# Rank search followed in every partition, residual added by accumulated transposes, in a pre-norm linear attention and mixture-of-depths kernel

## The diff under test

- The count's operands change places: a 128x128 matrix of ones is the stationary side and `reach` (with a 17th column of ones) the moving one, so that all 128 partitions hold the 17 counts. `rise_lanes`, `move_lanes` and `start_lanes` go, with the tables that they need; `climb_lanes`, a VectorE instruction with an accumulated sum, takes their place, and `reach_lanes` subtracts what was found so far.
- `back` and its fold go; the second product of y is a transpose of hT that accumulates in the same bank. bo and a 1 are added to hT as the bias of ScalarE's copies, and a -1 is taken off again in the statistics and in `y_gamma`.
- The orders on all engines and the use of the banks are new.

```diff
-            def rise_lanes(s, i):                     # ScalarE (sets 0 to 2), VectorE (set 3)
-                act.wait_ge(count_full[s], i + 1)
-                nc.scalar.activation(rise[row:row + LANES, part, l]..., counts_of(s, i)..., ACT.Sign, bias=0.5 - KEEP)
-            def step_tables(n):                       # twice, 8 instructions each
-                for i, step in enumerate(STEPS):
-                    last = nc.scalar.mul(rise_by[at:at + LANES, n, part, :], ones16[at:at + LANES, :], ...)
-            rank_rows()                               # 10 instructions of ScalarE
...
+            def climb_lanes(s, i):                    # VectorE
+                dve.wait_ge(count_full[s], i + 1)
+                nc.vector.scalar_tensor_tensor(out=climbed[:, s], in0=counts_of(s, i), scalar=KEEP - 0.5,
+                                               in1=climb[:, s, row_of(i)], op0=ALU.is_gt, op1=ALU.mult,
+                                               accum_out=found_after(s, i)).then_inc(found_set[s], 1)
...
             def reach_lanes(s, i):
-                dve.wait_ge(lanes_full[s], i + 1)
-                nc.vector.tensor_tensor(reach[:, c, :]..., key..., lanes_of(s, i)..., ALU.is_ge)
+                    dve.wait_ge(found_set[s], i)
+                    ins = nc.vector.scalar_tensor_tensor(out=o, in0=key, scalar=found_before(s, i), in1=above,
+                                                         op0=ALU.subtract, op1=ALU.is_ge)
...
             def count_lanes(s, i):
-                        last = nc.tensor.matmul(counts_of(s, i)[:, b - b0:b - b0 + 1], reach[:, T * b + t, :],
-                                                ones16[:, 0:1], start=(t == 0), stop=(t == T - 1))
+                    last = nc.tensor.matmul(counts_of(s, i), ones16[:], reach[:, T * b + t, :], start=(t == 0),
+                                            stop=(t == T - 1))
-            def move_lanes(s, i):
-                if part == 1:
-                    nc.tensor.matmul(lanes_of(s, i), rise_by[:, k, 0, :], rise[:, 0, l], start=True, stop=False)
-                last = nc.tensor.matmul(lanes_of(s, i), rise_by[0:row + 2 * LANES, k, part, :], ...)
...
             def y_half(u):
                 for t in range(TH):
                     o = y[:, t * P:(t + 1) * P]
-                    nc.tensor.matmul(o, qT[:, u, t * P:(t + 1) * P], M_sb[:, b], start=True, stop=False)
-                    last = nc.tensor.matmul(o, hT[:, u, t * P:(t + 1) * P], back[:], start=False, stop=True)
+                    nc.tensor.matmul(o, hT[:, u, t * P:(t + 1) * P], ident[:], is_transpose=True, start=True, stop=False)
+                    last = nc.tensor.matmul(o, qT[:, u, t * P:(t + 1) * P], M_sb[:, b], start=False, stop=True)
...
             def copy_hT(u):
-                nc.scalar.copy(hT[:, u], bank_of(("h", u))).then_inc(hT_done, 1)
+                nc.scalar.activation(hT[:, u], bank_of(("h", u)), ACT.Identity, bias=lift[:, 0:1]).then_inc(hT_done, 1)
...
+            def lift_by_bo():                         # VectorE, once, ahead of the fold of Wq and Wk
+                nc.vector.tensor_scalar(lift_mean[:], o, 1.0, 1.0 / D, ALU.add, ALU.mult)
+                nc.vector.tensor_scalar(lift[:], o, 1.0, None, ALU.add)
+                nc.vector.tensor_scalar(off_lift[:], ident[:], lift_mean[:, 0:1], None, ALU.subtract)
...
 # VectorE's end
-            drop(2)
-            rise_lanes(3, 7)
-            merge(4)
-            ties(3)
-            merge(5)
-            drop(3)
+            drop(2)
+            drop(3)
+            merge(4)
+            merge(5)
             merge(6)
             merge(7)
```

More of the change, by code:

```diff
@@ L25 @@
 BIAS_ROW = 32
-SLOTS = tuple((n // 4, 32 * (n % 4)) for n in range(UPPER)) + ((2, 0), (2, 32))
 BELOW = 2048
@@ L102, in preln_linear_attention_mod_ffn @@
         fraction, low_key = sb("fraction", [P, B * T]), sb("low_key", [P, B * T])
[L103 to L109, removed]
+        reach = sb("reach", [P, B * T, LANES + 1], BF16)
+        lane_no = sb("lane_no", [P, LANES])
+        lanes = sb("lanes", [P, len(STEPS), LANES])
+        climb = sb("climb", [P, B, len(STEPS) + 2, LANES + 1])
+        climbed = sb("climbed", [P, B, LANES + 1])
         over, over_sum = sb("over", [P, B * T], BF16), sb("over_sum", [P, B], BF16)
@@ L176, in preln_linear_attention_mod_ffn @@
         low_set = [sem(f"low_set{s}") for s in range(len(RANK_SETS))]
-        lanes_full = [sem(f"lanes_full{s}") for s in range(len(RANK_SETS))]
         reach_done = [sem(f"reach_done{s}") for s in range(len(RANK_SETS))]
         count_full = [sem(f"count_full{s}") for s in range(len(RANK_SETS))]
-        rise_done = [sem(f"rise_done{s}") for s in range(len(RANK_SETS))]
+        found_set = [sem(f"found_set{s}") for s in range(len(RANK_SETS))]
         tie_set, tie_full, drop_done = sem("tie_set"), sem("tie_full"), sem("drop_done")
@@ L283, in sum3_set, with batch_of, row_of, found_before @@
             return sum3_dve if SUM_BY[u] == "D" else sum3_act, by.index(u) + 1 if SUM_BY[u] == "D" else 2 * by.index(u) + 2
[L285 to L297, removed]
+        def batch_of(s):
+            b = RANK_SETS[s][0]
+            return b, slice(T * b, T * b + T)
+        def row_of(i):
+            return i + (i >= UPPER)
+        def found_before(s, i):
+            return climb[:, s, row_of(i), LANES:LANES + 1]
+        def found_after(s, i):
+            return climb[:, s, row_of(i) + 1, LANES:LANES + 1]
         def counts_of(s, i):
-            b0, nb, _, _ = of_set(s)
-            a = 2 * LANES * B + B * i
-            return bank_of(("r", s))[0:LANES, a:a + nb]
+            a = (LANES + 1) * i
+            return bank_of(("r", s))[:, a:a + LANES + 1]
         def ties_of(s):
-            b0, nb, _, _ = of_set(s)
-            a = 2 * LANES * B + B * len(STEPS)
-            return bank_of(("r", s))[:, a:a + T * nb]
+            a = (LANES + 1) * len(STEPS)
+            return bank_of(("r", s))[:, a:a + T]
         block = ctx.enter_context(nc.Block())
@@ L390, in rank_masks, with rank_lanes @@
                                         pattern=[[1, P]], channel_multiplier=-1).then_inc(rank_set, 1)
[L392 to L399, removed]
+            def rank_lanes():
+                nc.gpsimd.iota(lane_no[:], pattern=[[1, LANES]], base=0, channel_multiplier=0,
+                               allow_small_or_imprecise_dtypes=True)
+                nc.gpsimd.memset(reach[:, :, LANES:LANES + 1], 1.0)
+                link(nc.gpsimd.memset(climb[:], 0.0))
+                for i, step in enumerate(STEPS):
+                    last = nc.gpsimd.memset(climb[:, :, row_of(i), 1:LANES], step)
+                link(last)
+                for i0, i1 in ((0, UPPER), (UPPER, len(STEPS))):
+                    last = nc.gpsimd.tensor_tensor(lanes[:, i0:i1], lane_no[:].unsqueeze(1).to_broadcast([P, i1 - i0, LANES]),
+                                                   climb[:, 0, row_of(i0):row_of(i1 - 1) + 1, 1:2]
+                                                   .to_broadcast([P, i1 - i0, LANES]), ALU.mult)
+                last.then_inc(climb_set, 1)
             def first_roots(h):
@@ L495, in _ @@
             first_masks()
-            rank_counts()
+            value_masks()
+            rank_lanes()
             first_roots(0)
@@ L525, in _ @@
             roots3(3)
+            roots2(5)
+            gains3(0)
+            roots3(4)
+            shifts3(1)
             gains3(1)
-            roots2(5)
-            roots3(4)
-            gelu_sum(0)
-            shifts3(1)
             roots2(6)
@@ L534, in _ @@
             shifts3(2)
-            gelu_sum(2)
             roots3(6)
             shifts3(3)
+            gelu_sum(0)
             roots3(7)
-            shifts3(4)
-            gelu_sum(4)
-            gelu_sum(6)
-            gains3(2)
-            gelu_sum(5)
-            gains3(3)
-            gains3(4)
-            gelu_sum(1)
-            gelu_sum(3)
-            gelu_sum(7)
+            gains3(2)
+            gains3(3)
+            gelu_sum(5)
+            gelu_sum(6)
+            gelu_sum(1)
+            gains3(4)
+            gelu_sum(2)
+            gelu_sum(7)
+            gelu_sum(4)
+            gelu_sum(3)
+            shifts3(4)
         @block.scalar
@@ L741, in _ @@
             exp_q_half(4)
+            ln_norms(1)
+            exp_q_half(5)
+            seed_norms(1)
+            ln_norms(2)
+            square_seed(1)
+            seed_norms(2)
+            square_seed(2)
+            copy_hT(7)
             exp_k_half(6)
-            ln_norms(2)
-            exp_q_half(5)
-            seed_norms(2)
             y_stats(0)
-            square_seed(2)
+            exp_k_half(7)
+            square_k(6)
             copy_wz()
-            exp_q_half(6)
-            exp_k_half(7)
+            y_stats(1)
@@ L751, in _ @@
+            square_k(7)
             copy_hk(1)
-            step_tables(1)
-            square_k(6)
-            y_stats(1)
```

(323 more changed lines are left out.)

443 lines of the change are left out of this document (156 added, 287 removed), and 19 rows, old and new, of the table BANK_USES.

## The computation

```python
# x: (4, 1024, 128)
h = layernorm(x)
q, k, v = h @ Wq + bq, h @ Wk + bk, h @ Wv + bv         # 16 heads of 8
q, k = elu(q) + 1, elu(k) + 1
k = k / sqrt(sum(k * k) + 1e-6)                          # per head
out = (q k^T v per head) @ Wo + bo
x = x + layernorm(h + out) * gamma + beta                # the attention block's input is h
n = layernorm(x)
s = n @ w_router                                         # (4, 1024)
top = indices of the 768 largest s of each batch
f = n; f[top] = gelu(n[top] @ w_block)                   # all others keep n
x = x + f
```

## Where the time went without the edit

| | before |
|---|---|
| median of 3 runs | 88.51 us (88.40 to 88.62) |
| span of the profiled execution | 86.4 us |
| TensorE busy / weight loads | 76.8 / 64.5 us |
| VectorE busy | 74.3 us |
| ScalarE busy | 72.3 us |
| GpSimd busy | 55.4 us |

### One profiled run, no edit

One profiled execution on the slowest core, in us unless ns is written; L12 is line 12 of the kernel. 1 busy time (PEld: TensorE's weight loads), 2 busy tenths in 40 slices (PEclk: granted clock), 3 DMA queues, 4 the chain that ended last, 5 costly groups with the idle time before them and its releaser, 6 DMA issues.

```text
span 86.4 us, 2431 instructions
## 1 busy us (share of the span) xinstructions
PE 76.8 (89%) x791; PEld 64.5 (75%) x791; DVE 74.3 (86%) x255; ACT 72.3 (84%) x253; POOL 55.4 (64%) x108
## 2 busy tenths in 40 slices
PE   4999978999999999999989999999999999977300
PEld 1357635959797998899979999898888888856200
DVE  4369999999999999899895998998979887999970
ACT  5284799999999999998995999767799878799940
POOL 5879686098980837359998898987866994030000
PEclk9999999999999999999999999999999985555555
DMA  0988967930899949400493000070070299949984
GB/s 6 286 249 268 379 238 222 404 106 11 93 141 124 131 50 145 56 0 0 54 145 44 0 8 0 1 124 0 11 119 2 42 175 181 191 117 196 337 313 163
DMA packets 9793, 11.09 MB, mean 128 GB/s; under 512 B 947, under 2 KB 6454, under 8 KB 9782
## 3 DMA queue, kind: packets, MB, share of 16 engines
q0 software_dynamic: 5312, 4.20, 36.3%
q1 hardware_dynamic: 4032, 6.49, 21.9%
q10 hardware_dynamic: 438, 0.26, 1.0%
HBM read 4.66 MB, written 2.10 MB: 78 GB/s over the span
## 4 chain that ended last, share of the span: by engine, by line
ACT 41%; PE 29%; POOL 16%; issue 5%; DVE 4%; DVEq 1%; ACTq 0%; POOLq 0%
ACT norm_sb L697 8%; PE bank L1418 7%; POOL r L445 6%; PE bank L1267 6%; ACT rise_by L678 6%; PE bank L1399 6%; ACT exp_k L596 5%; POOL r L461 5%; ACT k_sb L600 4%; ACT exp_q L592 4%; ACT norm_sb L578 4%; ACT hT L588 3%; PE bank L1431 3%; ACT norm_sb L628 3%; POOL xb_sb L429 2%
## 5 line engine op out<-in xcount | busy, mean ns | idle before, releaser
L697 ACT ACTIVATE norm_sb<-xb_sb,shift,gain 128x128 f32<-128x128 f32 x32 | 13.2, 481 | 0.1
L1376 PE MATMUL bank<-M_sb,qT 128*128 128x128 f32 x64 | 12.5, 277 | 0.0
L1377 PE MATMUL bank<-back,hT 128*128 128x128 f32 x64 | 12.4, 275 | 0.0
L483 POOL DMA_DIRECT2D x_sb<-xb_sb x8 | 7.7, 1298 | 4.7 <-ACT x_sb L652 4.7
L1418 PE MATMUL bank<-ones,reach 128*16 128x1 bf16 x256 | 9.9, 164 | 0.3
L955 DVE SCALAR_TENSOR_TENSOR xb_sb<-bank,r,xb_sb 128x128 f32<-128x128 f32 x32 | 9.0, 342 | 1.3 <-issue 1.3
L652 ACT ACTIVATE x_sb<-bank,r 128x128 f32<-128x128 f32 x32 | 9.6, 369 | 0.2
L1376 PEld LDWEIGHTS bank<-M_sb,qT 128*128 128x128 f32 x64 | 9.7, 192 | 0.0
L628 ACT ACTIVATE norm_sb<-bank 128x128 f32<-128x128 f32 x32 | 8.5, 287 | 1.5 <-PE bank L1377 1.3
L1377 PEld LDWEIGHTS bank<-back,hT 128*128 128x128 f32 x64 | 9.7, 192 | 0.0
L1399 PE MATMUL bank<-wz_c,hT 128*128 128x129 f32 x64 | 9.7, 286 | 0.0
(11 more groups left out here) (151 smaller groups left out, 214.3 us busy)
## 6 DMA issues: line engine op xcount, KB each, us to landing
xb_sb<-in_L_attn_x_dram SPq DMA_DIRECT2D x4, 512.0 KB, 5.0
xb_sb<-beta_sb POOLq DMA_DIRECT2D x4, 512.0 KB, 6.5
x_sb<-xb_sb POOLq DMA_DIRECT2D x8, 256.0 KB, 4.7
x_sb<-in_L_attn_x_dram SPq DMA_DIRECT2D x7, 256.0 KB, 5.8
out_dram<-x_sb SPq DMA_DIRECT2D x7, 256.0 KB, 2.1
x_sb<-in_L_attn_x_dram SPq DMA_DIRECT2D x2, 128.0 KB, 2.7
out_dram<-x_sb SPq DMA_DIRECT2D x1, 128.0 KB, 1.9
out_dram<-x_sb ACTq DMA_DIRECT2D x1, 128.0 KB, 1.9
```

Source lines behind the costliest of these rows:

```text
L697: last = nc.scalar.activation(norm_sb[:, t], xb_sb[:, t], ACT.Identity, bias=shift3[:, t:t + 1], scale=gain3[:, t:t + 1])
L1376: nc.tensor.matmul(o, qT[:, u, t * P:(t + 1) * P], M_sb[:, b], start=True, stop=False)
L1377: last = nc.tensor.matmul(o, hT[:, u, t * P:(t + 1) * P], back[:], start=False, stop=True)
```

## Forecast, written ahead of the run

The prediction saw no single limit before the change, VectorE and ScalarE both being full in stretches, and VectorE as the limit after it. With at most 2 us of savings coming out, 88.5 - 1.9 = 86.6 us, range 84.5 to 88.9.

## On the chip

Run time went up by 2.6%.

The changed kernel takes 91.02 us (median, 90.83 to 92.51), the one before 88.56 us beside it: ratio 1.0262, 95% interval 1.0226 to 1.0298. By that ratio it is 2.3 us slower, where 1.9 us faster was forecast. The run of 92.51 us fell in a slower state and is left out of the ratio.

The account below looks back on a forecast made before the run.

Parts of the forecast that it names:

- VectorE pays and becomes the limit: VectorE, idle for 5.8 us between 10 and 82 us, takes 3.8 us more work and becomes the limit.
- The size of its new work: On VectorE, 32 climbs of 17 columns at about 0.16 us, 5 us, less some 1.2 us: 3.8 us more.
- 1.2 us of rises gone: VectorE loses eight rises in the rank part, some 1.2 us, taken off the climbs' 5 us.
- ScalarE gives up about 10 us: ScalarE loses step tables (4.9 us) and signs of the counts (4.1 us busy, 2.6 us waiting): about 10 us.
- TensorE gives up about 7.5 us: TensorE loses the `move_lanes` matmuls, about 4 us, and half of the second y product, about 3.5 us.
- the counts with full-width ones cost it little: On TensorE, full-width ones as stationary side cost no more than the old counts; seven small matmuls take 0.33 us.
- the last of the four rank sets comes home earlier: A rank step loses one hop between engines, bringing set 3 home earlier, but four merges stand behind its drop.
- The step that failed: With VectorE as the limit, at most 2 us of savings elsewhere can come out; 1.9 us was taken off.
- the large savings: Savings on engines other than VectorE: about 10 us of ScalarE's time, about 4 and 3.5 us of TensorE's.
- VectorE's 5.8 us of idle time: VectorE's idle time between 10 and 82 us in the kernel before, set against 3.8 us more work.
- The strongest way to the other side: A VectorE climb takes 0.28 us instead of 0.16, adding 3.8 us: 90.4 us; chance of slower 0.21.

## Afterwards

### Why the prediction was wrong

The main cause of the 2.3 us is an order on GpSimd that the change brought along, not the new way of the rank search. Two additions of beta, accumulating transfers that GpSimd issues, were put ahead of the shifts that ScalarE needs for its two normalised halves. With these shifts put back ahead of them, and nothing else, the changed kernel took 88.82 us beside 88.82 us of the kernel before (ratio 1.0001, 0.9979 to 1.0023).

- That VectorE pays and becomes the limit: right. It was busy for 76.4 us (74.3 before) and nearly without a pause from 30 to 80 us. In the changed kernel with the shifts put back and one late transfer of the end issued earlier, doing each of the 32 climbs twice, 3.0 us of stream, made the kernel 2.5 us longer.
- The size of its new work, forecast at 3.8 us: about right in sum, wrong in its terms. The 32 climbs took 0.09 us each to the next instruction, 3.0 us where 5.0 were taken, but the 24 reaches that now subtract a scalar went from 0.20 to 0.26 us, 1.4 us that were not seen. With 1.2 us of rises gone that makes an estimate of 3.2 us. VectorE's whole busy time rose by 2.1 us; the rest is not accounted for.
- That ScalarE gives up about 10 us: right, its busy time fell by 10.7 us. That TensorE gives up about 7.5 us and the counts with full-width ones cost it little: roughly right. Its busy time fell by 5.7 us, and eight counts took 0.39 us at half clock, 0.34 before.
- That the last of the four rank sets comes home earlier: right. Its last counts started at 79.21 us, 79.71 before, though the first M matrix came 2.9 us late; with the shifts put back they started at 77.11 us.
- **The step that failed** is the sum's last one, that of the large savings "at most 2 us can come out", with 1.9 us taken off. It treated the new orders as neutral: it counted VectorE's 5.8 us of idle time as free to be filled, and priced no new wait. The traces show that of the 5.3 us of it between 30 and 78 us 4.2 us were indeed filled, and that new gaps came in its place: 3.1 us more up to 30 us (2.2 of them between 20 and 30), and 1.4 us more between 78 us and VectorE's last instruction. Most of the first is the shifts' wait: GpSimd issued the two transfers from 16.43 to 19.81 us, ScalarE stood idle until 20.53, and as its instructions run in order, the seeds of the key norms behind it came at 22.08 instead of 18.81 us and the first M matrix at 30.98 instead of 28.08.
- Two new orders made that wait. In the kernel before, the first of these normalisations started no earlier (20.61 us), but the seeds stood ahead of it on ScalarE; the change put them behind it. Mending the order on GpSimd was enough; leaving it and putting only the seeds ahead was not tried, so it is open whether that would have done as well. Both orders stood in the code of the change, and the price of the transfers in the trace of the kernel before, where GpSimd spent 1.55 to 1.77 us on each issue of this kind.
- The second gap, 1.82 us ahead of the fourth merge, was one accumulating transfer issued last of eight. With it issued earlier, and the shifts mended, the kernel took 87.88 us (ratio 0.9890, 0.9853 to 0.9927), against 1.0001 with the shifts alone: 1.0 us.
- The strongest way to the other side that was named, a climb of 0.28 us, did not happen (0.09 us). Slower came by a way that was not named.

So with these two orders mended the new rank search and the cheaper residual are together worth about 1.0 us, half of what was forecast. That VectorE's added stream, some 3.2 us by the estimate, takes most of what the other engines give up is the likely reason. A first theory of the loss, that the fold of the weights came too late in the first 10 us, fell: with the old order there the kernel took 93.08 us, as GpSimd's shift came 1.2 us later still.

Not tried were the rank search alone in the old orders and the transposed residual alone, so their shares of the 1.0 us stay open.

TensorE's clock can cost about 1 us in the middle. In the kernel with its first 10 us in the old order TensorE's idle time of 3.02 us ended at 24.26 us, and the granted clock from 24 to 26 us was 0.51, the lower of its two levels of 2.4 and 1.2 GHz. Two other runs had their shifts at the same time (20.39 and 20.42 us): the changed kernel with only the late transfer issued earlier had full clock from 20 to 30 us and copied the first M at 31.10 us; the one with every climb done twice, at half clock from 24 to 26 us, copied it at 32.33 us, long before its first climb. The Trainium skill, in TensorE: Matmul & The Clock Gate, section "What's actually happening", says that the throttled clock is the default and activity releases it; the trace agrees, full clock ahead of the pause, half behind it, and full again from 28 us on. In the changed kernel that pause was shorter, 1.46 us, and the clock stayed at 1.00 in the profiled execution.

### What to carry to other kernels

When a change comes with new orders, read the diff of the orders as work of its own: for every instruction that moved ahead of another on an in-order engine, ask who waits for the one behind, and charge the duration of the one ahead. Small operations that feed another engine's queue (here two 8-column instructions for a shift) go ahead of transfers whose result nobody reads for another 15 us (landed at 23.2 us, first read by VectorE at 39.3). And idle time of the limiting engine is filled only if its inputs come in time: a sum over busy times gives at best what can be gained, not what will be.

### What the runs showed of the hardware

- Issuing an accumulating transfer of 512 KB keeps GpSimd itself busy: two of them took 3.38 us, as long as two roots of 128x8 (1.63 us each). The Trainium skill, in DMA: Bandwidth & Descriptors, section "SWDGE vs HWDGE vs iDMA", says that for transfers issued from GpSimd one of its cores computes the descriptors in software, and that accumulation is tied to this path; the traces agree with the former in so far as each issue held GpSimd for this long, and no run here tried another path.
- A VectorE instruction with an accumulated sum of 17 columns from PSUM, with its read-out, took 0.09 us to the next one, while a comparison of 128 columns that first subtracts a scalar per partition took 0.26 us against 0.20 us of a plain one.
- Matmuls of 17 columns against a 128x128 bf16 stationary matrix of ones took nearly as long as those of one column against a stationary 128x16 before: eight with their tails 0.39 us against 0.34 us at half clock, 0.35 us in both kernels at full clock.
